# One fused transformer block: the instruction orders of four engines replaced

**Profile.** How to read it: one execution, slowest core, us unless ns; L and a number is a source line. 1 busy time by engine, 2 the same in 40 slices (tenths; PEclk the granted TensorE clock), 3 DMA queues, 4 the chain that set the end, 5 groups by cost and what they waited for, 6 DMA issues and landing times. The chain is left out here.

```text
span 159.7 us, 3896 instructions; the slowest of 8 cores (158.7 to 159.7 us)
## 1 busy us (share of the span) xinstructions
PE 148.0 (93%) x1464; PEld 137.7 (86%) x1464; DVE 112.5 (70%) x253; ACT 83.6 (52%) x165; POOL 56.6 (35%) x75
## 2 busy tenths in 40 slices
PE   7979889999929999999999999999989999799991
PEld 7968679799719999999999988999979988799990
DVE  1369899979994577777495636293885898675682
ACT  3177798988732362226414255219255922668950
POOL 3123778513274001034110046340139005167642
PEclk9999999999985799999999999999999999999999
DMA  3899700000000000000000000000000000000114
GB/s 76 192 302 274 275 2 6 0 0 4 0 0 0 0 4 0 4 0 0 6 0 4 0 2 4 0 0 4 2 4 0 4 2 0 0 4 0 66 53 149
DMA packets 3186, 5.76 MB, mean 36 GB/s; under 512 B 480, under 2 KB 1760, under 8 KB 3168
## 3 DMA queue, kind: packets, MB, share of 16 engines
q1 hardware_dynamic: 3168, 5.52, 11.9%
HBM read 4.47 MB, written 1.05 MB: 35 GB/s over the span
## 5 line engine op out<-in xcount | busy, mean ns | idle before, releaser
L374 POOL TENSOR_TENSOR yl<-yg,yh 128x512 fp32r<-128x512 f32 (+1 forms) x7 | 7.9, 1130 | 22.1 <-ACT yh L570 21.6
L629 DVE BATCH_NORM_STATS2 bn<-X 128x6 f32<-128x256 f32 x24 | 9.2, 418 | 7.3 <-DMA X<-x 5.8
L397 POOL TENSOR_TENSOR ve<-mv,ln_eps 128x2 f32<-128x2 f32 x10 | 2.4, 241 | 30.2 <-DVE mv L635 30.2
L536 ACT ACTIVATE ex_k<-ring 128x512 f32<-128x512 f32 x8 | 4.7, 594 | 13.6 <-PE ring L801 12.1
L553 ACT ACTIVATE gate<-ring,half_b 128x256 f32<-128x256 f32 x16 | 6.5, 468 | 8.5 <-PE ring L801 8.5
L351 POOL TENSOR_TENSOR X<-X,fout 128x512 f32<-128x512 f32 (+1 forms) x6 | 7.2, 1207 | 10.1 <-issue 7.6
L730 DVE TENSOR_TENSOR at<-ps_qk,dmask 128x512 f32<-128x512 f32 x16 | 10.2, 681 | 0.6 <-PE ps_qk L932 0.5
L399 POOL TENSOR_TENSOR rs<-ve,m_half 128x2 f32<-128x2 f32 x12 | 9.1, 757 | 3.6 <-DVE ve L639 2.9
L410 POOL TENSOR_TENSOR Sd<-S,power 128x260 f32<-128x260 f32 x6 | 4.2, 694 | 17.5 <-DVE S L745 9.0
L709 DVE SCALAR_TENSOR_TENSOR phi_k<-ring,ex_k 128x512 f32<-128x512 f32 x8 | 5.5, 685 | 5.8 <-ACT ex_k L540 5.7
L825 PE MATMUL ps_num<-blank 128*128 128x128 f32 x52 | 8.5, 340 | 1.1 <-DVE blank L585 1.1
(11 more groups left out here) (141 smaller groups left out, 455.7 us busy)
## 6 DMA issues: line engine op xcount, KB each, us to landing
out<-X SPq DMA_DIRECT2D x8, 128.0 KB, 1.9
X<-x SPq DMA_DIRECT2D x3, 256.0 KB, 7.5
phi_k<-w_k SPq DMA_DIRECT2D x1, 512.0 KB, 8.6
phi_q<-w_q SPq DMA_DIRECT2D x1, 512.0 KB, 9.3
qd<-w_v SPq DMA_DIRECT2D x1, 512.0 KB, 11.3
gate<-w_g SPq DMA_DIRECT2D x1, 512.0 KB, 11.8
at<-w_o SPq DMA_DIRECT2D x1, 512.0 KB, 12.4
X<-x SPq DMA_DIRECT2D x2, 128.0 KB, 2.6
```

The costliest lines, as they stand in the source:

```text
L374: eng.tensor_tensor(yl[c % 2][:, d, :], yg[:, d, :], yh[c % 2][:, d, :].bitcast(F32), ALU.subtract).then_inc(s_yl, worth(half))
L536: act.activation(ex[m][:, :, :], tile(m, i)[:, :].rearrange("p (d t) -> p d t", d=2), ACT.Relu, scale=-1.0).then_inc(s_neg[m], 1)
L629: last = dve.bn_stats(bn[:, at_, z, :], X[:, Z * g + z, :])
```

**Timings so far.**

- time, median of 3 runs: 161.53 us (161.29 to 161.68)
- the profiled execution: its own time: 161.52 us
- its span in the profile, slowest core: 159.7 us
- spans of the 8 cores: 158.7 to 159.7 us
- TensorE matmul busy: 148.0 us (93%)
- VectorE busy: 112.5 us (70%)
- ScalarE busy: 83.6 us (52%)
- GpSimd busy: 56.6 us (35%)
- mean granted TensorE clock, slowest core: 0.978

**Computes.**

```python
# x: (8, 1024, 256) float32; 8 heads of 64; the feed-forward part is used at the start and at the end
def ffn(x):                       # W_r, W_k, W_v: 256 x 256
    x_prev = shifted_by_one_token(x)
    xr = mu_r * x + (1 - mu_r) * x_prev
    xk = mu_k * x + (1 - mu_k) * x_prev
    return sigmoid(xr @ W_r.T) * (square(relu(xk @ W_k.T)) @ W_v.T)

def attn(x):                      # W_Q, W_K, W_V, W_g_w: 512 x 256; W_O: 256 x 512
    q, k = elu(x @ W_Q.T) + 1, elu(x @ W_K.T) + 1
    v = x @ W_V.T
    for t in tokens:              # gamma = sigmoid(decay_log), one for each head
        S = gamma * S + outer(k[t], v[t])
        z = gamma * z + k[t]
        out[t] = (S.T @ q[t]) / (z @ q[t] + 1e-6)
    return (out * sigmoid(x @ W_g_w.T + b_g)) @ W_O.T

x = x + 0.5 * ffn(layernorm(x))
x = x + attn(layernorm(x))
x = x + 0.5 * ffn(layernorm(x))
```

**Patch.** The four strings of order are replaced. No instruction's code changes, but a step can stand on another engine's list: of the weights' low parts, those of `q`, `g` and `fv` go from GpSimd's list to VectorE's; `mix_k_low:2`, `residual:0` and `q_decay:1` to `q_decay:3` go from VectorE's to GpSimd's; `residual:1` to `residual:3` and `mix_k_low:3` the other way; `norm:1` goes to ScalarE and `square:1` from it to VectorE. TensorE takes `g:0` and `g:1` ahead of `k:0`. One of the 26 `warm` matmuls now stands at the end of its list. The strings in full:

```diff
@@ -26,52 +26,51 @@
 
 
 PE_ORDER = """
-warm:1 warm:1 warm:11 warm:3 turn:0 warm:10 ffn_k:0a ffn_k:0b turn:1 ffn_r:0 ffn_v:0a ffn_v:0b turn:2 ffn_k:1 ffn_r:1
-ffn_k:2 ffn_v:1 b_turn:0 turn:3 ffn_r:2 q:0 v:0 v:1 q:1 ffn_v:2 b_turn:1 k:0 k:1 q:2 k:2 v:2 k_turn:0 scores:0 k:3
-ffn_k:3 g:0 q:3 g:1 state:0 numer:0 scores:1 ffn_r:3 y_turn:0 k_turn:1 b_turn:2 k_turn:2 scores:2 numer:1 state:1 g:2
-ffn_v:3 g:3 v:3 q:4 q:5 y_turn:1 scores:3 numer:2 state:2 project:0 v:4 project:1 k:4 b_turn:3 y_turn:2 numer:3 g:4
-k:5 v:5 y_turn:3 k_turn:3 k_turn:4 k:6 v:6 project:2 state:3 state:4 scores:4 q:6 k_turn:5 project:3 q:7 k:7 g:5
-turn:4 scores:5 numer:4 g:6 y_turn:4 numer:5 state:5 scores:6 ffn_k:4 project:4 k_turn:6 turn:5 y_turn:5 scores:7
-numer:6 state:6 v:7 project:5 g:7 y_turn:6 numer:7 ffn_r:4 y_turn:7 turn:6 project:6 project:7 ffn_k:5 ffn_k:6
-ffn_v:4 turn:7 ffn_r:5 ffn_r:6 ffn_v:5 ffn_k:7a ffn_k:7b ffn_v:6 ffn_r:7 ffn_v:7a ffn_v:7b
+warm:10 warm:3 warm:1 turn:0 warm:11 ffn_k:0a ffn_k:0b ffn_r:0 turn:1 ffn_v:0a ffn_v:0b turn:2 ffn_k:1 ffn_r:1 turn:3
+ffn_k:2 ffn_v:1 b_turn:0 ffn_r:2 q:0 g:0 g:1 v:0 q:1 b_turn:1 k:0 v:1 k:1 ffn_v:2 k:2 q:2 scores:0 g:2 k_turn:0 q:3
+k_turn:1 k:3 scores:1 numer:0 state:0 state:1 g:3 k_turn:2 ffn_k:3 scores:2 numer:1 y_turn:0 v:2 b_turn:2 ffn_r:3
+ffn_v:3 k:4 v:3 k_turn:3 q:4 k:5 scores:3 numer:2 state:2 y_turn:1 q:5 v:4 v:5 scores:4 numer:3 state:3 b_turn:3 g:4
+y_turn:2 project:0 project:1 y_turn:3 q:6 k_turn:4 k:6 q:7 k:7 scores:5 numer:4 state:4 k_turn:5 project:2 v:6 g:5
+project:3 turn:4 v:7 scores:6 numer:5 state:5 y_turn:4 k_turn:6 g:6 y_turn:5 g:7 turn:5 project:4 numer:6 scores:7
+state:6 y_turn:6 project:5 numer:7 ffn_k:4 y_turn:7 ffn_r:4 project:6 turn:6 project:7 ffn_k:5 ffn_r:5 ffn_v:4 turn:7
+ffn_k:6 ffn_r:6 ffn_v:5 ffn_k:7a ffn_k:7b ffn_v:6 ffn_r:7 ffn_v:7a ffn_v:7b warm:1
 """
 ACT_ORDER = """
-rests:0 turned:0 w_high:fk prev_k:0 prev_r:0 w_high:fr relu:0a relu:0b turned:1 prev_k:1 prev_r:1 w_high:q ffn_gate:0
-turned:2 decays:0 prev_k:2 prev_r:2 relu:1 mix_k_high:2 square:1 ffn_gate:1 w_high:v mix_r_high:2 relu:2 w_high:fv
-square:2 turned:3 x_high:0 prev_k:3 ffn_gate:2 prev_r:3 square_high:2 q_neg:0 q_exp:0 values:0 w_high:k values:1
-q_neg:1 mix_r_high:3 q_exp:1 w_high:o x_high:1 k_neg:0 w_high:g k_exp:0 k_neg:1 k_exp:1 mix_k_high:3 q_neg:2 q_exp:2
-k_neg:2 values:2 k_exp:2 k_neg:3 k_exp:3 relu:3 square_high:3 q_neg:3 q_exp:3 gates:0 gates:1 ffn_gate:3 x_high:2
-y_high:0 gates:2 values:3 gates:3 q_neg:4 q_exp:4 q_neg:5 y_high:1 q_exp:5 values:4 k_neg:4 k_exp:4 x_high:3 gates:4
-k_neg:5 k_exp:5 y_high:2 values:5 y_high:3 k_neg:6 k_exp:6 values:6 q_neg:6 q_exp:6 k_neg:7 k_exp:7 q_neg:7 q_exp:7
-gates:5 turned:4 prev_k:4 prev_r:4 mix_r_high:4 mix_k_high:4 y_high:4 gates:6 relu:4 square:4 turned:5 prev_k:5
-y_high:5 prev_r:5 mix_k_high:5 square_high:4 mix_r_high:5 values:7 gates:7 y_high:6 ffn_gate:4 turned:6 y_high:7a
-y_high:7b prev_k:6 prev_r:6 mix_k_high:6 relu:5 mix_r_high:6 square:5 square_high:5 relu:6 turned:7 prev_r:7 prev_k:7
-ffn_gate:5 mix_k_high:7a mix_k_high:7b ffn_gate:6 mix_r_high:7a square_high:6 mix_r_high:7b relu:7a relu:7b
+rests:0 turned:0 prev_k:0 w_high:fk w_high:fr prev_r:0 relu:0a w_high:fv norm:1 relu:0b ffn_gate:0 turned:1 prev_k:1
+prev_r:1 turned:2 prev_k:2 w_high:q prev_r:2 mix_k_high:2 relu:1 w_high:g turned:3 prev_k:3 prev_r:3 mix_r_high:2
+ffn_gate:1 decays:0 relu:2 square:2 x_high:0 square_high:2 w_high:v q_neg:0 ffn_gate:2 q_exp:0 w_high:o gates:0
+w_high:k gates:1 values:0 q_neg:1 q_exp:1 mix_k_high:3 x_high:1 k_neg:0 mix_r_high:3 k_exp:0 values:1 k_neg:1 k_exp:1
+k_neg:2 k_exp:2 q_neg:2 q_exp:2 gates:2 q_neg:3 q_exp:3 k_neg:3 k_exp:3 relu:3 gates:3 square_high:3 x_high:2
+ffn_gate:3 values:2 k_neg:4 k_exp:4 q_neg:4 values:3 y_high:0 k_neg:5 q_exp:4 k_exp:5 q_neg:5 q_exp:5 y_high:1
+values:4 values:5 x_high:3 gates:4 y_high:2 q_neg:6 q_exp:6 k_neg:6 q_neg:7 k_exp:6 k_neg:7 y_high:3 q_exp:7 k_exp:7
+values:6 gates:5 turned:4 prev_k:4 values:7 mix_k_high:4 prev_r:4 gates:6 y_high:4 mix_r_high:4 turned:5 prev_k:5
+prev_r:5 mix_k_high:5 gates:7 y_high:5 y_high:6 mix_r_high:5 relu:4 y_high:7a square:4 ffn_gate:4 y_high:7b turned:6
+prev_k:6 square_high:4 prev_r:6 relu:5 mix_k_high:6 mix_r_high:6 ffn_gate:5 square_high:5 turned:7 prev_k:7 prev_r:7
+relu:6 mix_k_high:7a mix_k_high:7b ffn_gate:6 mix_r_high:7a square_high:6 relu:7a mix_r_high:7b relu:7b
 square_high:7a square:7b square_high:7b ffn_gate:7
 """
 DVE_ORDER = """
-stats:0a stats:0b moments:0 norm:0a norm:0b stats:1 mix_k:0a moments:1 mix_k:0b mix_r:0a mix_r:0b norm:1 square:0a
-stats:2 moments:2 w_low:fr square:0b mix_k:1 norm:2 mix_r:1 stats:3 ffn_out:0a ffn_out:0b moments:3 residual:0a
-residual:0b b_stats:0a mix_k:2 b_stats:0b b_moments:0 mix_k_low:2 mix_r:2 norm:3 b_norm:0 w_low:v ffn_out:1 gammas:0
-x_low:0 b_stats:1 mix_k:3 b_moments:1 mix_r:3 square_low:2 b_norm:1 q_phi:0 w_low:k q_phi:1 mask:0 ffn_out:2 x_low:1
-mix_r_low:3 k_phi:0 powers:0 k_phi:1 mask:1 q_phi:2 b_stats:2 k_phi:2 k_decay:0 b_moments:2 k_phi:3 square:3 b_norm:2
-w_low:o masked:0 q_phi:3 outputs:0 s_add:0 masked:1 k_decay:1 q_decay:1 gated:0 x_low:2 k_decay:2 outputs:1 s_add:1
-square_low:3 q_decay:2 ffn_out:3 b_stats:3 b_moments:3 masked:2 y_low:0 q_decay:3 gated:1 q_phi:4 q_phi:5 q_decay:4
-outputs:2 s_add:2 b_norm:3 b_residual:0 masked:3 b_residual:1 gated:2 k_phi:4 x_low:3 stats:4 outputs:3 k_phi:5
-gated:3 k_decay:3 k_decay:4 moments:4 k_phi:6 b_residual:2 s_add:3 k_decay:5 s_add:4 norm:4 q_phi:6 b_residual:3
-stats:5 masked:4 q_phi:7 k_phi:7 outputs:4 masked:5 moments:5 gated:4 mix_k:4 mix_r:4 norm:5 masked:6 outputs:5
-s_add:5 k_decay:6 gated:5 mix_k:5 b_residual:4 mix_r:5 y_low:5 masked:7 mix_k_low:5 mix_r_low:5 s_add:6 outputs:6
-b_residual:5 stats:6 moments:6 gated:6 norm:6 outputs:7 square_low:4 gated:7a gated:7b b_residual:6 mix_k:6 mix_r:6
-b_residual:7 stats:7a stats:7b moments:7 norm:7a norm:7b square:6 ffn_out:4 mix_r:7a mix_k:7a mix_k:7b mix_k_low:7a
-mix_r:7b mix_r_low:7a square:7a ffn_out:5 square_low:7a mix_r_low:7b residual:5 ffn_out:6 square_low:7b ffn_out:7a
-ffn_out:7b residual:7b
+stats:0a stats:0b moments:0 norm:0a norm:0b mix_k:0a mix_k:0b stats:1 moments:1 mix_r:0a square:0a mix_r:0b stats:2
+moments:2 square:0b w_low:fr norm:2 ffn_out:0a mix_k:1 mix_r:1 ffn_out:0b stats:3 moments:3 b_stats:0a mix_k:2
+b_stats:0b norm:3 mix_r:2 square:1 b_moments:0 w_low:q mix_k:3 b_norm:0 mix_r:3 ffn_out:1 w_low:g x_low:0 residual:1
+b_stats:1 w_low:v w_low:fv b_moments:1 q_phi:0 gammas:0 b_norm:1 w_low:k mask:0 q_phi:1 mask:1 x_low:1 square_low:2
+k_phi:0 powers:0 k_phi:1 mix_k_low:3 ffn_out:2 w_low:o k_phi:2 residual:2 masked:0 q_phi:2 q_decay:0 b_stats:2
+mix_r_low:3 k_decay:0 q_phi:3 b_moments:2 k_decay:1 k_phi:3 s_add:0 s_add:1 masked:1 outputs:0 k_decay:2 b_norm:2
+square:3 gated:0 outputs:1 square_low:3 x_low:2 masked:2 ffn_out:3 k_phi:4 residual:3 y_low:0 q_phi:4 b_stats:3
+k_decay:3 k_phi:5 s_add:2 gated:1 b_moments:3 masked:3 q_phi:5 b_norm:3 outputs:2 s_add:3 x_low:3 outputs:3 gated:2
+y_low:2 q_decay:4 b_residual:0 q_decay:5 b_residual:1 gated:3 q_phi:6 masked:4 k_phi:6 k_decay:4 q_phi:7 stats:4
+k_phi:7 y_low:3 b_residual:2 s_add:4 k_decay:5 moments:4 norm:4 masked:5 outputs:4 b_residual:3 mix_k:4 stats:5
+q_decay:6 q_decay:7 mix_r:4 s_add:5 moments:5 outputs:5 gated:4 k_decay:6 norm:5 masked:6 mix_k_low:4 gated:5 mix_k:5
+mix_r:5 b_residual:4 outputs:6 s_add:6 masked:7 b_residual:5 stats:6 moments:6 gated:6 outputs:7 gated:7a gated:7b
+norm:6 y_low:7a mix_r_low:5 b_residual:6 y_low:7b stats:7a b_residual:7 mix_k:6 stats:7b moments:7 mix_r:6 square:5
+norm:7a norm:7b mix_k_low:6 mix_r_low:6 ffn_out:4 square_low:5 residual:4 mix_k:7a mix_k:7b mix_r:7a mix_r:7b
+mix_k_low:7a square:6 mix_k_low:7b ffn_out:5 square_low:6 mix_r_low:7b square:7a residual:5 square_low:7a ffn_out:6
+square_low:7b residual:6 ffn_out:7a ffn_out:7b residual:7b
 """
 POOL_ORDER = """
-rstd:0 rstd:1 rstd:2 w_low:q rstd:3 w_low:fk b_rstd:0 mix_r_low:2 residual:1 b_rstd:1 w_low:fv residual:2 mix_k_low:3
-w_low:g b_rstd:2 q_decay:0 s_decay:1 s_decay:2 residual:3 b_rstd:3 y_low:1 y_low:2 q_decay:5 y_low:3 s_decay:3
-s_decay:4 rstd:4 q_decay:6 s_decay:5 rstd:5 mix_k_low:4 y_low:4 q_decay:7 mix_r_low:4 s_decay:6 rstd:6 y_low:6
-y_low:7a y_low:7b mix_k_low:6 rstd:7 square_low:5 mix_r_low:6 residual:4 mix_k_low:7b square_low:6 residual:6
-residual:7a
+rstd:0 w_low:fk rstd:1 rstd:2 residual:0a residual:0b rstd:3 mix_k_low:2 b_rstd:0 mix_r_low:2 b_rstd:1 q_decay:1
+b_rstd:2 q_decay:2 q_decay:3 s_decay:1 s_decay:2 s_decay:3 b_rstd:3 s_decay:4 y_low:1 rstd:4 s_decay:5 rstd:5
+s_decay:6 y_low:4 y_low:5 mix_k_low:5 rstd:6 mix_r_low:4 y_low:6 square_low:4 rstd:7 mix_r_low:7a residual:7a
 """
```

**After the run.** The kernel now needs 3.9% less time.

The kernel after took 154.7 to 155.2 us, against 161.4 us before. The ratio of the two is 0.9611 (95% interval 0.9576 to 0.9646), which is 6.3 us less.

The account below looks back on a forecast made before the run. TensorE was taken to bound the kernel, its matmuls filling 148.0 of the 159.7 us span. 161.5 less 3.2 (hole) less 2.9 (clock) is 155.4; with 0.4 put back, 155.8 us, 8 times in 10 between 153.6 and 158.8.

Parts of the forecast that it names:

- The mechanism that it named: Beside two wide GpSimd subtractions, VectorE's mask:1 scans take 4.50 us (mask:0: 1.36), so q_phi:2 is late for TensorE.
- 0.4 us for new waits: Allowance added back to the forecast time for small new waits, 0.4 us.
- The hole, forecast as 3.2 us: TensorE's largest wait, near 45 us, for q_phi:2 on VectorE; its removal was to save 3.2 us.
- The clock, forecast as 2.9 us: TensorE busy at half speed from 48.0 to about 53.7 us, behind the hole; full clock was to save about 2.9 us.
- VectorE pays about 3 us for the low parts, and the scans give it back.: First 50 us: three low parts add some 3 us to VectorE, mostly paid by 3.1 us from faster scans.
- g:0 and g:1 ahead give TensorE work while VectorE catches up.: Near the masks, g:0 and g:1 moved ahead on TensorE give it work while VectorE catches up; no separate size given.
- Nothing large changes in the second half.: Second half of the kernel, where TensorE's waits are under 1 us each: no large change claimed.
- The rival of the prediction: VectorE's extra 3 us starves TensorE in the first 40 us; hole moves, clock drops: 163 to 164 us; chance of slower 0.10.

**Why the prediction was right, and where its terms were off.**

The forecast was 155.8 us (153.6 to 158.8); the measured time is 154.7 to 155.2 us, by a ratio of 0.961. The mechanism that it named is the main cause, and was shown by runs. That its sum came out so near was partly luck: it put 6.1 us on the hole and the clock, less 0.4 us for new waits, where the runs give 4.6, and nothing on a gain of 1.6 us elsewhere.

- **The main cause.** VectorE's four scans of the second decay mask ran while GpSimd did two wide subtractions, and took 4.50 us instead of 1.36. That made VectorE late with the step that empties a bank of the ring, left TensorE idle for 3.2 us, and was followed by some 3 to 6 us at the lower clock, by core. With nothing changed in the kernel before but a wait that holds GpSimd back until the masks are made, the scans took 1.36 us and the kernel 156.74 us: 4.6 of the 6.3 us. With useless GpSimd subtractions put beside the masks of the kernel after, the scans stretched by 3.6 us and the kernel took 158.2 us, about 3 us more.
- **The hole, forecast as 3.2 us.** It cost 2.4 us of the time, the difference between the kernel with the hole filled by idle matmuls (159.2 us) and the one without the collision (156.74 us). On the slowest cores of the two profiles the step behind the hole did start 3.1 us earlier without the collision, but TensorE then met a new wait of 0.3 us a few steps on, at the first numerators.
- **The clock, forecast as 2.9 us.** This term was mis-sized. With the hole filled the clock stayed at 1.00 and the time fell by 2.1 us (1.8 to 2.5). The forecast took half of the 5.7 us at a granted clock of 0.50 on the slowest core as lost. In the trace a pass of four matmuls started 0.85 us after the one before it at that clock and 0.47 us after it at full clock, and the same stretch of work took 2.6 us more on that core than at full clock. Two other cores lost as much, the remaining five only 1.3 to 1.6 us, and with the clock held the slowest core is another one, which was late already at the start; so the time of the kernel fell by less than the worst core lost.
- **"VectorE pays about 3 us for the low parts, and the scans give it back."** This held: the low parts of two attention weights took 1.22 us each on VectorE and the smaller one 0.68 us, and up to the step that TensorE had waited for VectorE was busy for 38.0 us against 37.8 before; the step was made at 47.22 us against 47.26. TensorE now had four products to do ahead of it that used to stand behind it, and one fewer of another kind. Over the whole span VectorE's busy time rose by 3.3 us (112.5 to 115.8), most of it behind 100 us (40.1 to 42.8), which the forecast left out.
- **"g:0 and g:1 ahead give TensorE work while VectorE catches up."** They cover part of it only. With the collision put back and that order kept, a wait of 1.7 us opened further ahead, for q_phi:1; the clock then fell on one of 32 cores, and the kernel was still about 3 us faster than the kernel before.
- **"Nothing large changes in the second half."** This step failed. The change is 1.6 us faster than the kernel before without its collision (155.1 against 156.7 us), and part of that is in the last 25 us: TensorE's wait of 0.95 us for the last output transpose is gone, since a feed-forward product was moved in front of it. From the last numerators to TensorE's last product, that moved product left out, the kernel after needs 21.0 us where the kernel before without its collision needed 22.0 us. Put into the latter alone, the new tail did save 1.1 us there, but the place that the moved product had left gaped: waits of 0.84 and 0.86 us, a fallen clock on four cores, and 157.66 us in all. So the tail's gain needs the new middle of the lists as well. On core 0 TensorE of the kernel after is 1.0 us ahead already at the end of the last numerators (the moved product left out), and 2.0 us at its last product; over the eight cores the last product ends at 147.2 to 148.5 us against 150.1 to 150.9 us. Not all of that reaches the time: behind the last product three cores of the kernel after, the slowest among them, need 4.6 to 4.9 us, the others 3.5 to 3.8 us, and all cores without the collision 3.5 to 4.3 us. VectorE's last instruction ends at 149.63 us on the slowest core and at 149.59 us on core 0, yet their spans are 153.4 and 152.2 us, so the difference lies behind the engines' work, where only the last stores are left; why they take longer on some cores was not tested.
- **The rival of the prediction**, that VectorE's added load in the first 40 us moves the hole and the clock falls again (163 to 164 us), did not happen: TensorE was busy for 10.00 us in each of the windows from 30 to 40 and 40 to 50 us, at a clock of 1.00.

The scans read both their inputs from SBUF, and so do GpSimd's subtractions. The single scan that waited longest took 2497 ns where the median is 408 ns, as long as GpSimd's low part of w_g (2.46 us). The scans that write the masks in the kernel before (count, duration in ns as min, median and max, first and last start):

```profile
L599 DVE TENSOR_TENSOR_SCAN dmask<-gammas,ident x8: 392/408/2497, 36.3 to 46.9; 128x128 f32<-128x128 f32 x8
```

Of these, the first two and the last two of the second mask:

```profile
L599 DVE TENSOR_TENSOR_SCAN dmask<-gammas,ident x2: 415/925/1435, 42.8 to 43.2; 128x128 f32<-128x128 f32 x2
...
L599 DVE TENSOR_TENSOR_SCAN dmask<-gammas,ident x2: 392/1444/2497, 44.5 to 46.9; 128x128 f32<-128x128 f32 x2
```

And in the kernel after:

```profile
L598 DVE TENSOR_TENSOR_SCAN dmask<-gammas,ident x8: 398/401/418, 35.2 to 38.3; 128x128 f32<-128x128 f32 x8
```

The four scans of the second mask are thus not slowed evenly: in order they took 415, 1435, 2497 and 392 ns. The second was held until about the end of GpSimd's first subtraction (42.85 to 44.32 us), the third until about the end of its second (44.28 to 46.74 us). The Trainium skill, page "SBUF — State Buffer", section "Who interferes with whom", says that a VectorE instruction with two SBUF inputs contends with a GpSimd instruction that reads SBUF, and that the ports which the two share are an exclusive lock, so that the order of issue decides which of them blocks; the trace agrees, with a first scan that began just ahead of GpSimd's subtraction and took 415 ns, and the two held ones behind it. The same section says that a VectorE instruction with at most one SBUF input, outside the two-port performance modes, does not contend; where GpSimd was held back until the masks were made, its subtraction of w_g lay beside phi_k (0.69 us) and kd (0.68 us), each with an operand in PSUM, and both kept their durations (0.67 us each before), so the trace agrees there too.

**What to carry to other kernels.**

Look for one instruction form that has two very different durations in one kernel, and for what GpSimd ran beside the slow one; a wait or a move in the order is enough to part them. Price a hole in TensorE's work with the clock that falls behind it, but read that price from the spacing of like passes at both clocks and over all cores. Where the slowest of eight cores is the time, count a clock that falls on only some cores in full: here 11 of 40 cores were enough to lengthen all five runs. An order that moves a filler step to a wait near the end takes it from where it was: look for the wait that it was covering there.

**What the runs showed of the hardware.**

- Two short waits were enough for the clock to fall on some cores. After waits of 0.84 and 0.86 us, with TensorE busy 1.16 and 1.14 us in two windows of 2 us, four of eight cores of one execution went to a granted clock of 0.50 (the 1.2 GHz level), and the other four, with the same waits, stayed at 1.00. The four had spans about 1.5 us longer. In five executions 11 of 40 cores had the mean clock of these four, 0.989; behind one longer wait of 1.7 us, in another kernel of this case, only 1 of 32 did.
- The same hole costs cores unequally: in the kernel before, all eight waited for the same step, and their mean granted clocks lay between 0.976 and 0.989. In other executions five of 120 cores kept 1.000 through it and were some 2.5 us shorter than those with the lowest clocks.
- Matmuls on blank data, whose result nobody reads, gave back 2.1 us when they filled a hole of 3.2 us.
